# First attention: weight planes between the scores of units 1 and 2, the first part complete within the products, and fewer planes per unit

**Profiler page.** How to read it: one execution, slowest core, us unless ns; L and a number is a source line. 1 busy time by engine, 2 the same in 40 slices (tenths; PEclk the granted TensorE clock), 3 DMA queues, 4 the chain that set the end, 5 groups by cost and what they waited for, 6 DMA issues and landing times. The chain is left out here.

```text
span 2725.1 us, 41862 instructions
## 1 busy us (share of the span) xinstructions
PE 2401.1 (88%) x13578; PEld 1991.9 (73%) x13578; DVE 1567.1 (58%) x3018; ACT 1204.1 (44%) x2497; POOL 854.7 (31%) x959
## 2 busy tenths in 40 slices
PE   5599248988898887899899999999999999998998
PEld 3466136766666665788689898988888898987786
DVE  5566856666665665633466565655565565666421
ACT  1354135656565653322355454545454454543311
POOL 0022044334443541004053534435252535321000
PEclk8699669999999998899899999999999999998999
DMA  4021011011101100401101010000101010001200
GB/s 150 22 78 62 20 64 36 24 50 50 42 19 54 46 15 31 126 2 33 39 9 40 10 39 10 12 29 9 40 9 40 9 40 9 9 9 47 82 1 31
DMA packets 64031, 98.52 MB, mean 36 GB/s; under 512 B 6778, under 2 KB 35194, under 8 KB 62330
## 3 DMA queue, kind: packets, MB, share of 16 engines
q1 hardware_dynamic: 54074, 78.50, 8.8%
q10 hardware_dynamic: 9792, 17.83, 2.0%
HBM read 84.51 MB, written 15.99 MB: 37 GB/s over the span
## 5 line engine op out<-in xcount | busy, mean ns | idle before, releaser
L1945 POOL TENSOR_SCALAR a_prob<-a_prob,a_rec 128x768 f32<-128x768 f32 x256 | 232.5, 908 | 623.7 <-DVE a_rec L2214 623.7
L2109 ACT ACTIVATE a_ph<-psum 128x768 fp32r<-128x768 f32 x256 | 207.9, 812 | 444.4 <-PE psum L1986 444.4
L2219 DVE TENSOR_TENSOR a_pl<-psum,a_ph 128x768 fp32r<-128x768 f32 x256 | 244.9, 957 | 114.6 <-ACT a_ph L2109 114.5
L2208 DVE TENSOR_REDUCE a_nmax<-psum 128x1 f32<-128x768 f32 x256 | 244.3, 954 | 62.2 <-PE psum L87 61.1
L87 PE MATMUL psum<-a_ph,a_vh 128*128 128x256 f32 x768 | 240.1, 313 | 27.6 <-DVE a_ol L2225 26.0
L2102 ACT ACTIVATE a_prob<-psum,a_nmax 128x768 f32<-128x768 f32 x256 | 229.9, 898 | 36.9 <-DVE a_nmax L2208 35.6
L87 PE MATMUL psum<-a_pl,a_vh 128*128 128x256 f32 x768 | 220.3, 287 | 0.0
L87 PE MATMUL psum<-a_ph,a_vl 128*128 128x256 f32 x768 | 220.2, 287 | 0.0
L1986 PE MATMUL psum<-ident,a_prob 128*128 128x128 f32 x1536 | 213.0, 275 | 5.4 <-DVE a_pl L2219 2.8
L1986 PEld LDWEIGHTS psum<-ident,a_prob 128*128 128x128 f32 x1536 | 180.9, 141 | 22.4 <-issue 9.6
L87 PE MATMUL psum<-a_kh,a_qh 128*128 128x384 f32 x512 | 175.9, 344 | 6.3 <-issue 4.9
(11 more groups left out here) (280 smaller groups left out, 6523.7 us busy)
## 6 DMA issues: line engine op xcount, KB each, us to landing
a_raw<-in_group SPq DMA_DIRECT2D x8, 2048.0 KB, 7.8
a_raw<-in_group SPq DMA_DIRECT2D x8, 1536.0 KB, 9.0
g_wl<-dequantised SPq DMA_DIRECT2D x22, 512.0 KB, 3.6
dq_v<-in_nf ACTq DMA_DIRECT2D x35, 256.0 KB, 2.7
dequantised<-dq_turned ACTq DMA_DIRECT2D x33, 256.0 KB, 2.1
a_raw_o<-in_wo SPq DMA_DIRECT2D x16, 512.0 KB, 3.6
ix_raw<-in_idx_wq SPq DMA_DIRECT2D x16, 256.0 KB, 2.7
g_wl<-dequantised SPq DMA_DIRECT2D x44, 48.0 KB, 2.3
```

The costliest lines, as they stand in the source:

```text
L1945: nc.gpsimd.tensor_scalar(prob[:, v % 2, :], prob[:, v % 2, :], rec[:, v % 2:v % 2 + 1], 1.0, ALU.mult, ALU.mult).then_inc(normed, 1)
L2109: nc.scalar.activation(key_tiles(ph[:, (v // 2) % 2, :, (v % 2) * P:(v % 2 + 1) * P]), turned_banks, ACT.Copy).then_inc(pt_hi, 1)
L2208: nc.vector.tensor_reduce(nmax[:, s:s + 1], c.psum[:, 2 * s:2 * s + 2, 0:HK], mybir.AxisListType.XY, ALU.max, negate=True).then_inc(maxed, 1)
L2219: nc.vector.tensor_tensor(key_tiles(pl[:, m, :, cols]), turned_banks, f32(key_tiles(ph[:, m, :, cols])), ALU.subtract).then_inc(pt_lo, 1)
```

**Old kernel.**

| what | before |
| --- | --- |
| time, median of 3 | 2724.95 us |
| profiled execution: its own time, its span | 2726.86 us, 2725.1 us |
| mean granted TensorE clock, whole span | 0.943 |
| busy, whole span: TensorE, VectorE, ScalarE, GpSimd | 88%, 58%, 44%, 31% |
| first output-weight split (L1494), 8 groups | starts 394.9 to 1000.7 us |
| 878 to 909 us (products of one group) | TensorE busy 28.52 of 31.00 us, clock 1.00 |
| 914 to 924 us (first units of it) | TensorE busy 6.94 of 10.00 us, clock 0.66 |
| 924 to 954.5 us (units 1 to 6 of it) | TensorE busy 29.29 of 30.50 us, clock 1.00 |
| scores of one unit and its mask, clock 1.00 | 1.87 us (841.31 to 843.18 us) |
| one ScalarE plane, one VectorE plane | 0.67 us, 0.36 us |

**Computes.**

```python
def _L0_attn_ref(...):                      # 4 x 256 tokens, 32 heads
    q_lat = rmsnorm(hidden_states @ q_a_w, q_a_norm_w)
    q = (q_lat @ q_b_w)...                  # q_nope 128, q_pe 64 per head, q_pe rotated
    kv = (rmsnorm(kv_lat, kv_a_norm_w) @ kv_b_w)...
    scores = (q_nope . k_nope + q_pe . k_pe) * QKD ** (-0.5)
    scores = jnp.where(topk_mask & causal, scores, -jnp.inf)
    attn = jax.nn.softmax(scores, axis=-1)
    return (attn @ v).reshape(b, s, H * VD) @ o_w

def nf4_quant_dequant(w):                   # the fourth and sixth layers' weights
    flat = w.reshape(-1, 64)
    absmax = jnp.max(jnp.abs(flat), axis=1, keepdims=True)
    idx = jnp.searchsorted(bounds, flat / absmax)      # 15 bounds
    return (NF4_CODE[idx] * absmax).reshape(shape)
```

**Patch.** Of the 45 planes of a group, 15 are now added up wholly within the products, 6 between the scores of unit 1 and those of unit 2, and 24 in units 0 to 6, three or four in each (before: 14 in the products, one in unit 0, five in each of the units 1 to 6). Part 0 is transposed ahead of the scores of unit 0 instead of in unit 1, part 1 in unit 3 instead of 4, and part 2 ahead of the transposes of unit 7 instead of behind them. ScalarE makes planes 0 to 13 as before, then 15, 17, 19 and every third from 21 on: 25 of the 45 planes, as before. The copies, scales, stores, and the preparation of part 2 move with them.

```diff
--- before.py
+++ after.py
@@ -1259,12 +1259,13 @@
         absorb_bank = slot(1)
         EARLY = 3
         pe_rows = slice(64, 128)
-        LAST_SEVENTH = 4 * Dequant.STEPS - 18
-        on_act = lambda k: k < 14 or (k >= 15 and (k - 15) % 5 in (0, 2) and k != LAST_SEVENTH)
+        on_act = lambda k: k < 14 or (k % 2 == 1 if 15 <= k < 21 else k >= 21 and k % 3 == 0)
         beside = Beside(c.dequant, NF_BESIDE, on_act, 20 * Dequant.PARTS, (7, 7, 7))
 
-        product_planes = lambda k: range(2 * k, min(2 * k + 2, 15))
-        unit_planes = lambda u: range(15 + 5 * u, 20 + 5 * u) if u < 6 else ()
+        product_planes = lambda k: (range(0, 3) if k == 0 else range(2 * k + 1, 2 * k + 3)) if k < 7 else ()
+        fill_planes = range(15, 21)
+        edges = (21, 24, 27, 30, 34, 38, 42, 45)
+        unit_planes = lambda u: range(edges[u], edges[u + 1]) if u < 7 else ()
         place = lambda u: (u % B, u // B)
 
         def groups(eng, f):
@@ -1321,7 +1322,7 @@
                     for u in range(NU):
                         if u + 1 < NU:
                             normalise(u + 1)
-                        if u == 2 and not first:
+                        if u == 0 and not first:
                             beside.pool_scale(pool, g - 1, 2)
                     if not first:
                         beside.pool_scale(pool, g, 0)
@@ -1433,21 +1434,23 @@
                         last = pe.matmul(c.bank(4 + h // 2)[rows, :], kv[:, h, :], ow[:, h, :], start=True, stop=True)
                     last.then_inc(absorbed, 1)
 
+                    if not first:
+                        beside.tensor_turn(pe, g - 1, 0)
                     scores(g, 0)
                     scores(g, 1)
+                    if not first:
+                        beside.tensor_planes(pe, g - 1, fill_planes)
                     pe.wait_ge(wo_lo, g + 1)
                     for u in range(NU):
                         if u + 2 < NU:
                             scores(g, u + 2)
-                        if u in (1, 4) and not first:
-                            beside.tensor_turn(pe, g - 1, u // 4)
+                        if u in (3, 7) and not first:
+                            beside.tensor_turn(pe, g - 1, (u + 1) // 4)
                         turn(g, u)
-                        if u == 7 and not first:
-                            beside.tensor_turn(pe, g - 1, 2)
                         if u:
                             weigh(g, u - 1)
                         if not first:
-                            beside.tensor_planes(pe, g - 1, unit_planes(u - 1) if u else product_planes(NQ - 1))
+                            beside.tensor_planes(pe, g - 1, unit_planes(u))
                     weigh(g, NU - 1)
 
                 groups(pe, group)
@@ -1487,7 +1490,7 @@
                         if not first:
                             if k == 0:
                                 beside.load(act, g - 1, 2)
-                            beside.scalar_planes(act, g - 1, product_planes(k))
+                            beside.scalar_planes(act, g - 1, product_planes(k) if k < 7 else fill_planes[:2])
                     q_high(NQ - 1)
                     act.wait_ge(absorbed, g * 2 + 3)
                     act.wait_ge(projected, g * TT + 1)
@@ -1513,14 +1516,20 @@
                             act.wait_ge(projected, g * TT + 1)
                         nc.scalar.activation(oh[:, pr, b * S:(b + 1) * S], PO[:, 0:S], ACT.Copy).then_inc(o_hi, 1)
 
+                    if not first:
+                        beside.scalar_copy(act, g - 1, 0)
+                        beside.scalar_planes(act, g - 1, fill_planes[2:])
+                        beside.store(act, g - 1, 0)
                     exps(0)
+                    if not first:
+                        beside.scalar_planes(act, g - 1, unit_planes(0))
                     exps(1)
                     for u in range(NU):
                         n = g * NU + u
                         if u >= 2:
                             o_high(u - 2)
-                        if u in (1, 4) and not first:
-                            beside.scalar_copy(act, g - 1, u // 4)
+                        if u in (3, 7) and not first:
+                            beside.scalar_copy(act, g - 1, (u + 1) // 4)
                         act.wait_ge(turned, n + 3)
                         act.wait_ge(pv_done, n + 1)
                         nc.scalar.activation(p0h[:, u % 2, :, :].rearrange("p h s -> p (h s)"), PT0, ACT.Copy
@@ -1530,13 +1539,11 @@
                         if u + 2 < NU:
                             exps(u + 2)
                         if not first:
-                            if u in (1, 4):
-                                beside.store(act, g - 1, u // 4)
-                            beside.scalar_planes(act, g - 1, unit_planes(u))
+                            if u == 3:
+                                beside.store(act, g - 1, 1)
+                            beside.scalar_planes(act, g - 1, unit_planes(u + 1))
                             if u in (0, 3):
                                 beside.load(act, g - 1, u // 3)
-                            if u == 7:
-                                beside.scalar_copy(act, g - 1, 2)
                     o_high(NU - 2)
                     o_high(NU - 1)
                     if not first:
@@ -1600,7 +1607,11 @@
                         if not first:
                             beside.vector_planes(dve, g - 1, product_planes(k))
 
+                    if not first:
+                        beside.vector_scale(dve, g - 1, 0)
                     q_low(NQ - 1)
+                    if not first:
+                        beside.vector_planes(dve, g - 1, fill_planes)
                     dve.wait_ge(wo_hi, g + 1)
                     nc.vector.tensor_tensor(wol[:, :, :].rearrange("p a n -> p (a n)"), c.banks(4, 2),
                                             f32(woh[:, :, :]).rearrange("p a n -> p (a n)"), ALU.subtract).then_inc(wo_lo, 1)
@@ -1629,6 +1640,8 @@
 
                     maxes(0)
                     maxes(1)
+                    if not first:
+                        beside.vector_planes(dve, g - 1, unit_planes(0))
                     recip(0)
                     for u in range(NU):
                         n, s = g * NU + u, u % 2
@@ -1636,8 +1649,8 @@
                             recip(u + 1)
                         if u >= 2:
                             o_low(u - 2)
-                        if u in (1, 4, 7) and not first:
-                            beside.vector_scale(dve, g - 1, u // 3)
+                        if u in (3, 7) and not first:
+                            beside.vector_scale(dve, g - 1, (u + 1) // 4)
                         if u + 2 < NU:
                             maxes(u + 2)
                         dve.wait_ge(pt_hi, n * 2 + 2)
@@ -1645,8 +1658,8 @@
                         nc.vector.tensor_tensor(flat(p0l[:, s, :, :]), PT0, flat(f32(p0h[:, s, :, :])), ALU.subtract
                                                 ).then_inc(pt_lo, 1)
                         if not first:
-                            beside.vector_planes(dve, g - 1, unit_planes(u))
-                            if u == 1:
+                            beside.vector_planes(dve, g - 1, unit_planes(u + 1))
+                            if u == 0:
                                 beside.prepare(dve, g - 1, 2)
                             if u == 6:
                                 beside.prepare(dve, g, 0)
```

**After the run.** The kernel now needs 0.6% less time.

The kernel after takes 2708.52 us, the median of 4 runs (2706.78 to 2713.58), where the kernel before, run beside it, takes 2725.59 us (4 runs, 2723.15 to 2728.86). The ratio is 0.994, with a 95% interval of 0.9922 to 0.9957, so about 17 us are gained.

The account below looks back on a forecast made before the run. TensorE sets the pace: 6.3 us a group saved, less about 1 us for later exponentials and 0.8 us in unit 7, leaves 4.5 us, 31 us over 7 groups. A few taken off gives 2697 us, range 2684 to 2715.

Parts of the forecast that it names:

- Planes and transposes moved into the wait: TensorE's wait before unit 2's scores: six planes 2.6 us, plane 14 0.4, early part 0 transposes about 0.5; 3.5 us saved.
- The low clock: Behind TensorE's 4.4 us wait: scores of unit 2 take 3.42 us, 1.87 usual at full clock; 1.55 us a group probably saved.
- The exponentials 1 us later: On VectorE, three planes at 0.36 us before the output-weight split delay maxima, exponentials and unit 2's scores about 1 us.
- The early transposes of part 0: Part 0's scale stands behind VectorE's seventh split, so unit 0's scores start about 2.5 us late, hidden in the old wait.
- The last unit: In unit 7, part 2's transposes come ahead of the unit's own and their wait for the scale is open: 0.8 us.
- The way to the other side: Part 0's scale wait is 4 us, low clock stays, unit 7 loses 2 us: each group 1 us later, 2732 us.

**Why the prediction was right, and where its sizes were off.**

The forecast was 2697 us, within 2684 to 2715, with 0.87 for faster. The time is 2708.5 us: right in direction and inside the range, but the gain was 17 us and not 28. A group was to lose 4.5 us; it lost 3.1 us where the clock holds, and 1.6 us on average over the six groups compared in the profiled executions. (A plane is one comparison of the weights that are dequantised beside the attention; a part is 15 of them.)

**The main cause.** In TensorE's 4.4 us wait between the scores of units 1 and 2 its clock fell (granted 0.50 from 915.2 to 921.8 us, with the wait from 912.6 to 917.1), so that about the next 5 us of work ran at the lower of its two levels, 1.2 GHz, and the scores of unit 2 took 3.42 us instead of 1.87. With planes in that wait the clock stays at 2.4 GHz, granted 1.00. This is most of the gain: when the kernel before was given 16 matmuls of no use in the same place, and nothing else, it took 2714.0 us against 2728.1, and a group went from 88.65 to 86.69 us; the change takes a group to 85.58 us where the clock holds. So by this run 1.96 of 3.07 us a group are the clock, and about 1.1 us is left for planes and transposes moved off the path. (TensorE's busy time in a group, for the same work, fell by 2.6 us, from 79.06 to 76.50, so the clock's share may be larger.) With the wait's planes taken out again and spread over units 0 to 2, the time was 2729.4 us, no faster than before: the wait itself was only 1.5 us long and the clock did not fall behind it, but a group without a costly fall was 1.4 us longer than with the planes in the wait, and the clock fell behind the last wait of 6 of 7 groups.

The rule that the Trainium skill states for this (TensorE: Matmul & The Clock Gate, the section "What's actually happening") is that the slow clock is the default and activity releases it. By that rule any matmuls serve, useful or not, and the run with the filler agrees with it: 1.00 is granted where 0.66 was.

**Planes and transposes moved into the wait, 3.5 us a group at 0.43 us a plane.** The size was right, 2.6 us for the six, but what it buys was put too high. TensorE's waits in a group sum to 9.4 us before and 9.0 us after in a group at full clock. The one wait was filled and others grew: 1.5 us for the early scale of part 0, 1.2 us for plane 14, 0.8 us in unit 3, and 0.8 and 2.1 us in unit 7.

**The low clock, 1.55 us a group.** Too small: the forecast counted the scores of unit 2 alone, and the transposes behind them ran at the low clock too. With matmuls of no use in the wait a group was 1.96 us shorter.

**The exponentials 1 us later, by three VectorE planes ahead of the output-weight split.** Right: the output-weight split starts 1.1 us later in the group and the scores of unit 2 start 1.3 us later, 43.54 us in place of 42.22. The early transposes of part 0 were to make the scores of unit 0 2.5 us late, hidden in the old wait. These scores start 3.3 us later in the group (37.2 us in place of 33.9), and it did hide: with the transposes put behind the first scores the kernel took 2711.0 us, no different from the change as it is.

**A wait that was not foreseen.** The forecast had no term for the transposes of part 1 in unit 3; the scores of unit 5 stand between the last plane and them. But VectorE first waited 1.23 us for ScalarE's split of an earlier unit, whose place is behind ScalarE's planes, and TensorE waited 0.79 us for the scale. No run takes this wait away, nor the 1.2 us for plane 14, so what they cost is not measured.

**The last unit, 0.8 us a group.** This is the term that was most too small. It was priced as the open wait for the scale alone. With the transposes of part 2 ahead of those of unit 7, the copy also stands ahead of the unit's own copies on ScalarE, so the last wait grew from 1.33 to 2.10 us as well; and in 3 of 7 groups of the profiled execution the clock fell behind it, for 2.4 us each (groups of 88.0 us beside those of 85.6). With those transposes and the copy alone put back behind, the kernel took 2697.2 us and all its groups 84.1 to 84.3 us: 1.4 us a group and the falls that cost 2.4 us each came from this one place. (The clock still fell in 3 of 7 groups, ahead of the scores of unit 0, where TensorE would otherwise have waited 1.5 us, and that cost nothing.) These 11 us are what the forecast was too fast by. That the kernel mended there lands on the forecast is partly chance, since the clock's share was set too small and the wait in unit 3 was left out.

**The way to the other side.** It had the low clock staying where it was. It left that place, and came up in another, behind the last wait. Unit 7 did lose nearly the 2 us that this way gave it (0.8 us for the scale and 0.8 us of the longer last wait, with 2.4 us more in 3 of 7 groups), but that did not outweigh the gain.

**What to carry to other kernels.**

Where a tuned TensorE stream has one long wait, look at the granted clock behind it: filling the wait pays first by the clock, and a few matmuls that nobody reads show in one run how much of it is clock and how much is moved work. Then sum the waits of a whole period before and after. A wait that is filled often comes back elsewhere, and each new place in a list that lets an engine wait for another (here a transpose in front of the unit's own) has to be priced with what stands behind it on every engine. Two lengths of an otherwise equal period are a sign that the clock falls in some of them; equal lengths do not show that it stays up, since a fall ahead of a wait costs nothing (here up to 1.5 us was hidden in this way).

**What the runs showed of the hardware that was not expected.**

A last wait of 2.10 us, after 2.5 us of transposes and small products and another wait of 0.78 us, was followed by the low clock in some groups and not in others, although the instructions and waits were the same: 3 of 7 groups in the change as it is, 6 of 7 with no planes in the long wait, and none where the last wait was 1.31 to 1.33 us and the other was absent. In the kernel with the last transposes put back the low clock also came at the end of the products, in 3 of 7 groups, with no wait above 1.53 us in the 30 us ahead of it. The same section of the Trainium skill's page TensorE: Matmul & The Clock Gate says that the point at which the clock switches is not tied to the kernel's own start, and the traces agree with it in that equal groups fare differently; no run here shows what ties it.

A VectorE plane takes 0.36 us in a row of others and took 1.49 us from 898.13 us on, while a GpSimd multiplication ran from 897.57 for 1.77 us; it ended 0.3 us behind it. All seven groups show this, and before the change one plane of each group took 1.51 us in the same way, beside a GpSimd addition. The Trainium skill (SBUF — State Buffer, the section "SBUF: two separate sides") says that GpSimd and certain VectorE instructions share a port pair, and that whichever starts first holds it for its whole instruction while the other is blocked, and these rows fit that; that a plane is such an instruction is not shown otherwise. The 1.2 us wait for plane 14 ends with this plane, at 899.67 us.
